# A graph layer on eight cores: fewer tiles multiplied in two halves, rounding on VectorE, centring in the middle

## What was changed

The last eight tiles, not twelve, are multiplied in two halves. VectorE rounds h itself (a copy to fp32r) in the same function that makes its lo, and ScalarE's two ways of doing it go. The centring moves from the end of VectorE's splits to between tiles 21 and 22. Layers of the first half follow each other after every second product group of the second half, where it was every third, and the splits of both engines are placed anew around them.

```diff
-REST_TILES = 12
+REST_TILES = 8
...
-    LAYERS_AFTER = {5: (0, 0), 8: (1, 0), 11: (0, 1), 14: (1, 1), 17: (0, 2), 20: (1, 2)}
-    PLAIN_AFTER = {20: 0, 23: 1}
+    LAYERS_AFTER = {3: (0, 0), 5: (1, 0), 7: (0, 1), 9: (1, 1), 11: (0, 2), 13: (1, 2)}
+    PLAIN_AFTER = {13: 0, 15: 1}
...
@@ ScalarE, relu
-                if half == 0 and l < LAYERS - 1:
-                    nc.scalar.activation(h_hi[:, b, :], ps_z[b][:, 0:HW], ACT.Relu,
-                                         bias=bias(b, l)).then_inc(h_hi_ready[b], 1)
-
-            def first_h_hi(b):
-
-                act.wait_ge(h_ready[0][b], 1)
-                nc.scalar.activation(h_hi[:, b, :], h[0][:, b, :], ACT.Copy).then_inc(h_hi_ready[b], 1)
@@ ScalarE, order
-            for i in range(PART_AT, TILES + 7):
+            for i in range(PART_AT, TILES + 5):
                 split_hi(i)
-            first_h_hi(0)
+            relu(0, 0, 0)
+            split_hi(TILES + 5)
+            relu(0, 1, 0)
+            split_hi(TILES + 6)
+            relu(0, 0, 1)
             split_hi(TILES + 7)
-            first_h_hi(1)
-            split_hi(TILES + 8)
-            relu(0, 0, 0)
-            split_hi(TILES + 9)
-            relu(0, 1, 0)
-            for i in range(TILES + 10, BLOCKS):
-                split_hi(i)
-            relu(0, 0, 1)
             relu(0, 1, 1)
@@ VectorE
-            def h_low(b, l):
+            def split_h(b, l):
 
                 dve.wait_ge(h_ready[0][b], l + 1)
+                nc.vector.tensor_copy(h_hi[:, b, :], h[0][:, b, :]).then_inc(h_hi_ready[b], 1)
                 dve.wait_ge(h_hi_ready[b], l + 1)
                 nc.vector.tensor_tensor(h_lo[:, b, :], h[0][:, b, :], h_hi[:, b, :].bitcast(F32),
                                         ALU.subtract).then_inc(h_lo_ready[b], 1)
@@ VectorE, order
-            for i in range(W_SPLIT_AT, TILES + 4):
+            for i in range(W_SPLIT_AT, W_SPLIT_AT + 2):
+                split_lo(i)
+            centre()
+            for i in range(W_SPLIT_AT + 2, TILES + 4):
                 split_lo(i)
             for b in range(2):
 
                 scale_half(b)
-                split_lo(TILES + 4 + b)
-                h_low(b, 0)
-            for i in range(TILES + 6, TILES + 8):
-                split_lo(i)
-            h_low(0, 1)
-            split_lo(TILES + 8)
-            h_low(1, 1)
-            for i in range(TILES + 9, BLOCKS):
-                split_lo(i)
-            h_low(0, 2)
-            h_low(1, 2)
-            centre()
+                split_h(b, 0)
+            split_lo(TILES + 4)
+            split_lo(TILES + 5)
+            split_h(0, 1)
+            split_lo(TILES + 6)
+            split_h(1, 1)
+            split_lo(TILES + 7)
+            split_h(0, 2)
+            split_h(1, 2)
```

## The computation

```python
def conv(x, a, eps, W, b):            # L = 3 layers, D = 128
    ax = a @ x
    h = ax + (1.0 + eps[0]) * ax
    for i in range(L):
        h = relu(h @ W[i].T + b[i])
    return h
out1 = conv(x, adj, eps1, W1, b1)     # x, x2: 4096 x 128; adj: 4096 x 4096, all float32
out2 = conv(x2, adj, eps2, W2, b2)
merged = concatenate((out1, out2), axis=1) @ Wm.T + bm
out = layernorm(x + merged, axis=-1)  # mean and variance over 128, eps 1e-5
```

## Baseline

| | before |
|---|---|
| median of 3 runs | 66.37 us (66.16 to 66.71) |
| profiled execution, its own time | 66.39 us |
| span of its slowest core, core 4 | 64.6 us |
| granted clock of the cores | 0.994 to 1.0 |
| PE / PE weight load busy | 57.3 / 46.2 us |
| VectorE / ScalarE busy | 43.2 / 41.9 us |
| DMA | 13.49 MB, mean 209 GB/s |
| chain that ended last | PE 42%, DMA 38%, ACT 5%, DVE 5% |

### One profiled run, no edit

One profiled execution on the slowest core, in us unless ns is written; L12 is line 12 of the kernel. 1 busy time (PEld: TensorE's weight loads), 2 busy tenths in 40 slices (PEclk: granted clock), 3 DMA queues, 4 the chain that ended last, 5 costly groups with the idle time before them and its releaser, 6 DMA issues.

```text
span 64.6 us, 989 instructions; the slowest of 8 cores (63.3 to 64.6 us)
## 1 busy us (share of the span) xinstructions
PE 57.3 (89%) x321; PEld 46.2 (71%) x321; DVE 43.2 (67%) x122; ACT 41.9 (65%) x106; POOL 3.5 (5%) x10
## 2 busy tenths in 40 slices
PE   5949579989999999999999999999999999999500
PEld 1303345845788888885588699999999999989400
DVE  0000846946999969605599999999885839837830
ACT  5300355555999655505799999999588954587640
POOL 1001211000000000070000000000000000000030
PEclk9999999999999999999999999999999999999999
DMA  0598999799999999999999999889810000000022
GB/s 0 143 312 158 306 344 293 211 280 299 348 380 361 339 303 306 276 262 340 391 346 298 326 288 271 254 273 221 207 54 0 0 0 0 0 0 0 0 81 81
DMA packets 6676, 13.49 MB, mean 209 GB/s; under 512 B 752, under 2 KB 2416, under 8 KB 6672
## 3 DMA queue, kind: packets, MB, share of 16 engines
q1 hardware_dynamic: 6624, 13.31, 67.9%
q0 software_dynamic: 48, 0.13, 0.6%
HBM read 13.18 MB, written 0.26 MB: 208 GB/s over the span
## 4 chain that ended last, share of the span: by engine, by line
PE 42%; DMA 38%; ACT 5%; DVE 5%; SPq 4%; issue 1%; ACTq 0%
DMA raw<-in_full 38%; PE ps_ax L435 20%; PE ps_half L435 14%; SPq L167 4%; DVE lo L313 2%; PE ps_z L474 2%; ACT hi L205 2%; PE ps_m L486 1%; ACT hi L203 1%; PE ps_z L495 1%; PE ps_z L464 1%; PE ps_z L466 1%; ACT y_out L231 1%; PE ps_z L465 1%; ACT std L225 1%
## 5 line engine op out<-in xcount | busy, mean ns | idle before, releaser
L205 ACT ACTIVATE hi<-raw 128x256 fp32r<-128x256 f32 (+1 forms) x43 | 20.9, 500 | 5.1 <-DMA raw<-in_full 4.4
L313 DVE TENSOR_TENSOR lo<-raw,hi 128x256 fp32r<-128x256 f32 (+1 forms) x43 | 22.6, 538 | 1.1
L435 PE MATMUL ps_ax<-hi 128*128 128x512 f32 (+1 forms) x62 | 19.5, 364 | 1.8 <-ACT hi L205 1.5
L203 ACT ACTIVATE hi<-raw 128x256 fp32r<-128x256 f32 x30 | 12.4, 414 | 9.9 <-DMA raw<-in_full 9.6
L435 PE MATMUL ps_ax<-hi,lo 128*128 128x512 f32 (+1 forms) x62 | 18.6, 349 | 0.0
L435 PE MATMUL ps_ax<-lo,hi 128*128 128x512 f32 (+1 forms) x62 | 18.5, 349 | 0.0
L308 DVE TENSOR_TENSOR lo<-raw,hi 128x256 fp32r<-128x256 f32 x31 | 13.0, 420 | 6.7 <-ACT hi L203 6.5
L435 PEld LDWEIGHTS ps_ax<-hi 128*128 128x128 f32 x62 | 11.2, 189 | 6.1 <-ACT hi L205 3.7
L435 PEld LDWEIGHTS ps_ax<-hi,lo 128*128 128x128 f32 x62 | 11.7, 189 | 1.6
L435 PEld LDWEIGHTS ps_ax<-lo,hi 128*128 128x128 f32 x62 | 11.7, 189 | 1.6
L435 PE MATMUL ps_half<-hi 128*128 128x256 f32 x24 | 6.9, 287 | 0.0
(11 more groups left out here) (60 smaller groups left out, 44.8 us busy)
## 6 DMA issues: line engine op xcount, KB each, us to landing
raw<-in_full SPq DMA_DIRECT2D x20, 384.0 KB, 11.3
raw<-in_first SPq DMA_DIRECT2D x12, 256.0 KB, 8.7
raw<-in_second SPq DMA_DIRECT2D x12, 128.0 KB, 3.6
par<-in_params SPq DMA_DIRECT2D x1, 580.0 KB, 12.3
out<-y_out POOLq DMA_DIRECT2D x1, 128.0 KB, 2.1
out<-y_out SPq DMA_DIRECT2D x1, 128.0 KB, 1.7
```

The costliest lines, as they stand in the source:

```text
L203: nc.scalar.activation(hi[:, s, X0:A0], raw[:, r, X0:A0], ACT.Copy).then_inc(x_hi_ready, 1)
L205: nc.scalar.activation(hi[:, s, cols], raw[:, r, cols], ACT.Copy).then_inc(hi_ready, 1)
L313: nc.vector.tensor_tensor(lo[:, s, cols], raw[:, r, cols], hi[:, s, cols].bitcast(F32), ALU.subtract).then_inc(lo_ready, 1)
L435: return nc.tensor.matmul(dst, x_part[:, s, x], adj_part[:, s, cols], start=start, stop=stop, skip_group_check=reopened)
```

## Forecast, written ahead of the run

PE, never resting from the 32nd microsecond to the last product, was taken to set the end by its work plus whatever stops it. Terms of -0.6 + 1.45 + 0.1 = +0.95 us gave 67.3 us, range 66.5 to 67.9.

## Measured

Change in run time: +3.4%.

| | before | after |
|---|---|---|
| median | 66.4 us (4 runs, 66.16 to 66.71) | 68.67 us (4 runs, 68.43 to 69.45) |
| ratio | | 1.034, 95% interval 1.027 to 1.041 |
| profiled execution, its own time | 66.39 us | 68.43 us |
| span, slowest core | 64.6 us (core 4) | 66.6 us (core 4) |
| PE busy / VectorE / ScalarE | 57.3 / 43.2 / 41.9 us | 59.0 / 44.6 / 39.5 us |

The account below looks back on a forecast made before the run.

Parts of the forecast that it names:

- The centring: Between tiles 21 and 22: holds VectorE 2.75 us; PE waits 1.3 us for x, then 0.15 us for lo.
- The step that failed: In the layers: VectorE has just enough time for rounding, subtraction and splits; 0.1 us of waiting allowed.
- The gain: Four more whole tiles and no wait for all of lo at tile 20: together about 0.6 us saved.
- Four tiles in one piece instead of two: A whole tile takes PE 1.36 us, two halves about 1.48; four tiles save some 0.4 to 0.5 us.
- the end of a short wait at tile 20: PE starts tile 20 at 36.27 instead of 36.44 us, as a whole tile wants x first: another 0.15 us.
- The way to the other side: On the last core PE trails VectorE enough at tile 22 for the centring to fit: 65.8 us; no chance stated.

## Afterwards

### Why the prediction was right in its direction and wrong in its size

**The main cause: PE waited for VectorE in two places.** The change made the kernel 2.27 us slower (66.4 to 68.67 us). The first wait is at tile 22, behind the centring; the second is in the layers, behind splits that ScalarE now makes late. With the centring alone put back behind VectorE's last split the kernel took 66.75 us; with ScalarE's splits alone put ahead of its ReLUs 67.64 us; with both 66.10 us (ratio to the kernel before 0.991, 0.987 to 0.995). The two together are the whole loss, and the centring is the larger one.

**The centring was priced nearly right.** The forecast said that it holds VectorE for 2.75 us, makes PE wait 1.3 us for x of tile 22, and then 0.15 us for the rest of lo: 1.45 us in all. Measured: it holds VectorE for 2.73 us; the second pair of products of tile 22 starts 1.45 us after it was due, the third 0.15 us later still, as lo of adj is ready only at 41.23 us, and the first of tile 23 another 0.12 us. So tile 22 took 3.09 us against 1.36 for tile 21, a loss of 1.73 where 1.45 was forecast. The 0.12 us is what a restart costs here: in the kernel before, too, a pair that had waited (32.06 us) was followed 0.57 us later instead of 0.455. The reason for the wait is VectorE's small lead: it ended tile 21 at 37.47 us, and PE wanted x of tile 22 at about 39.2 us, 1.75 us later. The centring and that split of 0.42 us are 3.15 us and do not fit, although VectorE is idle for a third of the span. And the place that the centring left was free: VectorE waits there for PE, 3.33 us in the changed kernel, and with the centring back at the end the kernel took 66.75 us, within 0.5% of the kernel before.

**It costs more where a tile is short for PE.** Moved alone, in the kernel with twelve halved tiles, it took 3.4 us (69.88 against 66.45 us): PE needs some 0.72 us for the first half of a tile (six matmuls 0.12 us apart) and 1.36 for a whole one, so it comes to tile 22 sooner and waits 2.37 us. About 1.5 us of the loss is a halved clock on five of the eight cores. The eight halved tiles of the change softened the blow.

**The step that failed: the forecast held that the closer layers leave VectorE just enough time, and allowed 0.1 us of waiting.** From the first product of the second halves to the first merge it took 9.80 us (9.79 or 9.80 on every core), where the same work at the pace of the kernel before is 8.73: 1.07 us of waiting. The forecast listed only VectorE's steps between two layers, rounding, subtraction and splits, and no step of ScalarE. But the change puts ScalarE's hi of the last three tiles between its ReLUs, and neither engine passed over an instruction that had to wait. ScalarE sat idle for 2.67 us before the first ReLU (until 50.97 us), then did the ReLU, then the split. VectorE's split of the same tile waited for that, and its rounding of h stood behind the split. So the path of a layer became ReLU 0.48, hi 0.31, lo 0.43, rounding 0.21 and subtraction 0.44 us, with PE waiting at the end of it. With the splits ahead of the ReLUs the stretch fell from 9.80 to 9.11 us. The remaining 0.38 us come with the rest of the new arrangement, most of them in a time in which VectorE never pauses: the closer layers, VectorE's rounding of h, or its two splits ahead of the second layer. These were not tried apart.

**The gain came out near its forecast, but not for the reasons given.** Four tiles in one piece instead of two were to save 0.4 to 0.5 us, at 0.1235 us a matmul, and the end of a short wait at tile 20 another 0.15 us. The 0.1235 was read from a piece of the chain that holds a late start and the end of its last matmul; from start to start the pace is 0.120 us and a halved tile costs 1.43 us against 1.36, so four tiles save 0.29 us. The wait at tile 20 and its slow restart made up 0.27 us on the slowest core, and nothing on three of the eight. Together 0.56 us on the slowest core, for the 0.6 us of the forecast; that the sum fits is partly luck. With the two waits undone, the 0.38 us that stay in the layers should leave 0.2 us of it. The measured times are 0.35 us (medians) to 0.6 us (ratio) below the kernel before; the profiles show no difference between tile 18 and the first merge (23.20 against 23.21 us), so where that came from stays open.

For the slowest core the sum should have been -0.56 + 1.73 + 1.07 = +2.24 us, which is what PE's starts show from tile 18 to the first merge (25.45 against 23.21 us). The way to the other side, that PE is far enough behind VectorE for the centring to fit, is excluded on this execution: all eight cores show the wait, 0.7 to 1.7 us long.

The clock is no part of the changed kernel's loss in the profiled execution: the granted clock reads 1.00 on all eight cores in every slice from 8 to 62 us. One of its four runs, 69.45 us, had a mean clock of 0.960 on its slowest core; that run has no trace, and its reason stays open. With the centring moved alone the granted clock was 1.00 or 0.50 on core 7, and 0.59, 0.70 or the like only in a slice in which it changed. The Trainium skill, TensorE: Matmul & The Clock Gate, section What's actually happening, states that the gate that follows PE's activity passes either 4 of 8 clock pulses (1.2 GHz) or 8 of 8 (2.4 GHz), and never a number between. The slices of that run agree.

### What to carry to other kernels

Slack of an engine is a matter of place: before moving a block of work into the middle of a stream, take from the timeline by how much the engine leads its consumer at that very item, and compare that with the block's length, not with the idle share. When two engines prepare the same data in order, look at what stands in both queues between a result and its use: work whose data is long there belongs ahead of the first instruction that waits, not between two that do. And test the parts of a combined change apart: here two placements lost 2.6 us or more, and without them the kernel was 0.35 to 0.6 us faster than the one before.

### What the runs showed of the hardware that was not expected

A pause of PE of 2.4 us went with a halved TensorE clock on five of eight cores. With the centring moved alone all eight cores waited 2.37 or 2.38 us at the same tile. Cores 0, 2, 4, 5 and 7 had mean clocks of 0.966 to 0.974 and spans of 67.2 to 67.8 us, cores 1, 3 and 6 had 0.994 to 0.997 and 65.7 to 66.4 us. The granted clock did not fall at one moment of the pause: on cores 0 and 4 it fell 0.1 to 0.25 us before PE started again, on core 5 0.3 us after that, on cores 7 and 2 0.6 and 0.9 us after. On core 7 it stood at 0.50 (1.2 GHz) from 40.2 to 43.5 us, with PE at work all that time. From the first product of the first halves to the first of the second halves the five took about 1.5 us longer than the other three (12.74 to 12.85 against 11.29 to 11.36 us). What sets these cores apart from the others is not known. The waits of 0.7 to 1.7 us in the changed kernel are not followed by such a fall on any core: all eight read 1.00 in every slice from 8 to 62 us of its profiled execution.
